# A two-layer attention and mixture kernel: another order in the attention body, one norm on another engine, and a loop in the last stage

## The chip, the cores and the metric

The kernel runs on 1 core of one Trainium2 chip. The metric is the device time of one execution in microseconds (us), the median of several runs.

## The reference, cut to what matters

Four steps over x of 16 batches x 512 rows x 256 features, each with a layernorm ahead of it and a residual add behind it. `ctx` has 64 rows a batch, so an attention has 512 queries and 64 keys, with 16 heads of 16 features.

```python
x = x + _L0_xattn_ref(_layernorm(x), ctx, ctx, ...)            # attention
x = x + _L0_ffn_ref(_layernorm(x), ...)                        # expert-choice mixture, 8 experts, top k tokens each
x = x + _L1_xattn_ref(_layernorm(x), ctx, ctx, masks, ...)     # attention with two masks
x = x + _L1_ffn_ref(_layernorm(x), ...)                        # all 8 experts, weights from a sigmoid and a zone
```

Each attention is softmax(Q K^T / 4) V and an output projection. Everything is float32.

## The kernel before, in words

The program is written engine by engine: every engine has its own list of instructions, in the order written by hand, and the lists meet at semaphores (`wait_ge`, `then_inc`). An instruction that waits holds everything behind it on its engine.

**Numbers in two parts.** A float32 operand of a product is split into a high part and the rest (`_hi`, `_lo`), and `three_passes` (lines 143 to 145) adds three matmuls in PSUM. The high part is a copy by ScalarE, and the low part is a subtraction by VectorE that needs the high part.

**The attention** (`attention`, used for both layers; the second has masks) handles one batch of 512 rows, in four tiles of 128, per body. `batches` runs body 0, then a hardware loop of six rounds with two bodies each, and then the last three bodies. The work of a batch is spread over several bodies. In body `b`, TensorE does:

- `scores(b, 0)`, line 567 to 578: the first 8 heads' transposed scores into banks 2 to 5, less the maxima; it needs `maxT` (`max_ready`), which `maxima_copy` of VectorE makes
- `turn_input(b + 1)`, line 523: 8 transposes of `normed` into banks 0 and 1; then ScalarE's `input_hi` (line 681, `nT_hi`) and VectorE's `input_lo` (line 783, `nT_lo`)
- `outputs(b - 1)`, lines 143 to 145: 24 matmuls of 256 columns with `wo`, into banks 6 and 7; it needs `aT_hi` and `aT_lo` of ScalarE's `attention_hi` (line 719) and VectorE's `attention_lo` (line 822). VectorE's `residual` (line 831) then makes `x_new`
- `scores(b, 1)`: the other 8 heads
- `queries(b + 1)`: 12 matmuls of 512 columns; it needs `nT_lo`. Then `queries_hi` (line 686) and `queries_lo` (line 788)
- per tile `t`: `weighted_values(b, t)`, line 593, 16 matmuls into bank 6 or 7, which VectorE's `normalise` (lines 810 and 812) takes; and `maxima(b + 1, t)`, line 546 (and 549 for the mask), two products into banks 2 and 3, each of which VectorE reduces (line 798) before the bank is written again. Behind tile 1 stands `turn_new(b - 1)`, line 663: 8 transposes of `normed_new`
- `turn_maxima(b + 1)`, line 556; `turn_attention(b)`, line 605; `route(b - 1)`, line 624: 16 matmuls for the router's logits, into bank 7, which VectorE's `router_copy` (line 817) takes

VectorE's `layernorms` (lines 105 to 136, `layernorm_stats`) computes mean and 1/sqrt of two tensors at once: the rows of batch b + 2 (`x_in`) and the new rows of batch b - 1 (`x_new`). `ahead_of_new` and `between` are work of VectorE that is put in the middle of it: `input_lo` and `residual` ahead of the stats of `x_new`, and `queries_lo` between two Newton steps. With `shift` (line 772), ScalarE then norms both tensors: `new_norm` (line 712) and `input_norm` (line 704). The first two batches are normed by VectorE (line 778) ahead of the loop.

**The zone mixture** (`zone_mixture`) takes the last part of the time: per batch and expert 24 matmuls of 512 columns and 24 of 256 columns. A pass of `steps(r, ...)` does two batches. ScalarE and VectorE run passes 1 to 6 as a hardware loop (`Fori`). TensorE has them written out, six copies of the same instructions.

Of the kernel before, what the change touches and what calls it, by code (L numbers as in the profile page):

```python
# [20 lines left out]
ALU = mybir.AluOpType  # L21
# [3 lines left out]
P = 128  # L25
# [29 lines left out]
def after(eng, sem, value):  # L55

    if not isinstance(value, int) or value > 0:
        eng.wait_ge(sem, value)
# [310 lines left out]
def attention(nc, const, kv, psum, src, dst, dst_normed, logits_all):  # L369
# [11 lines left out]
    with ExitStack() as ctx:  # L381
# [16 lines left out]
        aT_hi, aT_lo = sc.sb("aT_hi", [P, KC, S], F32R), sc.sb("aT_lo", [P, KC, S], F32R)  # L398

        stats, mv = sc.sb("stats", [P, 2 * TT, 6]), sc.sb("mv", [P, 2 * TT, 2])  # L400
        rstd, shift = sc.sb("rstd", [P, 2 * TT]), sc.sb("shift", [P, 2 * TT])
        tmp = sc.sb("ln_tmp", [P, 2, 2 * TT])
        mask_cur = sc.sb("mask_cur", [P, 2, S], BF16) if masked else None

# [112 lines left out]
        def _(pe):  # L517
# [41 lines left out]
            def scores(b, p, c):  # L559
                if c == 0:  # L560
                    pe.wait_ge(q_lo, done(KC, b, KC))
                    pe.wait_ge(max_ready, b + 1)
                else:
                    pe.wait_ge(exp_done, done(NP, b, c * PAIR_ROWS))
                quarters = [(psum[:, 2 + j, :], slice(j * ROWS, (j + 1) * ROWS), slice(2 * j, 2 * j + 2)) for j in range(PAIR_ROWS)]
                for out, rows, heads in quarters:
                    pe.matmul(out, kb_hi[rows, p, c, heads, :], qT_hi[rows, p, c, :], start=True, stop=False)
                for out, rows, heads in quarters:
                    pe.matmul(out, kb_hi[rows, p, c, heads, :], qT_lo[rows, p, c, :], start=False, stop=False)
                for out, rows, heads in quarters:  # L570
                    pe.matmul(out, kb_lo[rows, p, c, heads, :], qT_hi[rows, p, c, :], start=False, stop=False)
                for out, rows, heads in quarters:
                    m = pe.matmul(out, const["negsel"][rows, c, :], maxT[rows, :], start=False, stop=not masked)
                    if not masked:
                        m.then_inc(st_made, 1)
                if masked:
                    for out, rows, heads in quarters:
                        pe.matmul(out, const["keysel"][:, 0:2, :], mask_cur[:, p, :], start=False, stop=True).then_inc(st_made, 1)  # L578
# [29 lines left out]
            def outputs(b):  # L608
                pe.wait_ge(a_lo, done(KC, b, KC))
                for t in range(TT):  # L610
                    if t == 2:
                        after(pe, lg_out, b)
                    for c in range(KC):
                        rows = slice(t * P, (t + 1) * P)
                        m = three_passes(pe, psum[:, 6 + t // 2, (t % 2) * D:(t % 2 + 1) * D], aT_hi[:, c, rows], aT_lo[:, c, rows],
                                         kv["wo_hi"][:, c, :], kv["wo_lo"][:, c, :], c == 0, c == KC - 1)
                    if t % 2:
                        m.then_inc(o_made, 1)

            def route(b):  # L620
                pe.wait_ge(new_out, b + 1)
                for t in range(TT):
                    for c in range(KC):
                        m = pe.matmul(psum[:, 7, t * PE_COLS:(t + 1) * PE_COLS], newT[:, c, t * P:(t + 1) * P], kv["wr"][:, c, :],
                                      start=(c == 0), stop=(c == KC - 1))
                m.then_inc(lg_made, 1)

# [2 lines left out]
            def body(b, p, half):  # L630
                nxt = there(b + 1)
                scores(b, p, 0)
                if nxt:
                    turn_input(b + 1, 1 - p)
                if there(b - 1):
                    outputs(b - 1)
                scores(b, p, 1)
                if nxt:
                    queries(b + 1, 1 - p)
                for t in range(TT):  # L640
                    weighted_values(b, p, t)
                    if nxt:
                        maxima(b + 1, 1 - p, [t])
                    if t == 1 and there(b - 1):
                        if nxt:
                            pe.wait_ge(q_lo, done(KC, b + 1, KC))
                        else:
                            pe.wait_ge(a_lo, done(KC, b, 0))
                        turn_new(b - 1, 1 - p)
                if nxt:  # L650
                    turn_maxima(b + 1)
                turn_attention(b)
                if there(b - 1):
                    route(b - 1)

            def turn_new(b, p):
                pe.wait_ge(norm_out, done(TT, b, TT))
# [8 lines left out]
            def close(n):  # L666
                outputs(n - 1)
                turn_new(n - 1, 1)
                route(n - 1)
            turn_input(0, 0)  # L670
            queries(0, 0)
            maxima(0, 0, range(TT))
# [4 lines left out]
        def _(act):  # L677
# [19 lines left out]
                after(act, lg_made, b)  # L697
                act.activation(newT[:, :, :], psum[:, 0:KC, :], ACT.Copy).then_inc(new_out, 1)

            def input_norm(b, p):  # L700
                act.wait_ge(shifted, b - 1)
                after(act, turned, b)
                for t in range(TT):
                    act.activation(normed[:, t, :], x_in[:, p, t, :], ACT.Identity, bias=shift[:, t:t + 1],
                                   scale=rstd[:, t:t + 1]).then_inc(norm_in, 1)

            def new_norm(b, p, half):
                act.wait_ge(shifted, b + 2)
                after(act, stored[p], half * (16 * STORES))
                after(act, new_turned, b)  # L710
                for t in range(TT):
                    act.activation(normed_new[:, p, t, :], x_new[:, p, t, :], ACT.Identity, bias=shift[:, TT + t:TT + t + 1],
                                   scale=rstd[:, TT + t:TT + t + 1]).then_inc(norm_out, 1)

            def attention_hi(b):
# [5 lines left out]
            def body(b, p, half):  # L721
                exps(b, range(0, 4))
                if there(b + 1):
                    input_hi(b + 1, 1 - p)
                exps(b, range(4, 8))
                if there(b + 1):
                    queries_hi(b + 1, 1 - p)
                if there(b - 1):
                    new_norm(b - 1, 1 - p, half + p - 1)
                if there(b + 2):  # L730
                    input_norm(b + 2, p)
                if there(b - 1):
                    new_copy(b - 1)
                attention_hi(b)

# [8 lines left out]
        def _(dve):  # L744
# [8 lines left out]
            def layernorms(b, p, half, ahead_of_new=None, between=None):  # L753

                ahead, new = there(b + 2), there(b - 1)

                def before_input():
                    dve.wait_ge(x_loaded[p], half * 16 + 32)
                    after(dve, norm_in, done(TT, b + 2, 0))

                def before_new():
                    ahead_of_new()
                    dve.wait_ge(x_ready, done(KC, b - 1, KC))
                    after(dve, norm_out, done(TT, b - 1, 0))

                kinds = [(x_in[:, p, :, :], 0, before_input)] * ahead + [(x_new[:, 1 - p, :, :], 1, before_new)] * new
                xs, parts, before = zip(*kinds)
                steps = ln_steps(len(xs))
                layernorm_stats(dve, xs, parts, stats, mv, rstd, tmp, ln, ln_start(b), passed, before, between)
                dve.wait_ge(ln, ln_start(b) + steps)  # L770
                cols = slice(0 if ahead else TT, 2 * TT if new else TT)
                dve.scalar_tensor_tensor(shift[:, cols], mv[:, cols, 0], -1.0, rstd[:, cols], ALU.mult, ALU.mult).then_inc(shifted, 1)

            def input_norm(b, p, tiles=range(TT), col=0):
                if 0 in tiles:
# [38 lines left out]

            def router_copy(b):
                dve.wait_ge(lg_made, b + 1)
                dve.tensor_copy(logits_all[:, bass.ds(b * TT, TT), :], psum[:, 7, 0:TT * PE_COLS].rearrange("p (t e) -> p t e", e=PE_COLS)[:, :, 0:8]).then_inc(lg_out, 1)

            def attention_lo(b):
                for c in range(KC):  # L820
# [13 lines left out]
            def body(b, p, half):  # L834
# [2 lines left out]
                    mask_of(b + 1, 1 - p)  # L837

                def ahead_of_new():
                    if nxt:  # L840
                        input_lo(b + 1)
                    if there(b - 1):
                        residual(b - 1, 1 - p, half + p - 1)

                def between():
                    if nxt:
# [5 lines left out]
                    ahead_of_new()  # L852
                    between()
                for t in range(TT):
                    normalise(b, t)
                    if nxt:
                        maxima(b + 1, [t])
                if nxt:
                    maxima_copy(b + 1)
                attention_lo(b)  # L860
                if there(b - 1):
                    router_copy(b - 1)

            def close(n):
                layernorms(n, 0, B // 2, lambda: residual(n - 1, 1, B // 2 - 1))
# [720 lines left out]
def zone_mixture(nc, const, psum, logits, temperature, x, x_normed, w_gate, w_up, w_down, out):  # L1586
# [6 lines left out]
    with ExitStack() as ctx:  # L1593
# [79 lines left out]
        def _(pe):  # L1673
# [50 lines left out]
            turn(0, 0, 0)  # L1724
            gate_up(0, 0, 0, True)
            steps(0, False, True)
            for r in range(1, LAST):
                steps(r, False, False)
            steps(LAST, True, False)

# [215 lines left out]
```

## Time and profile before

| | |
|---|---|
| median of 3 runs | 2527.97 us (2525.43 to 2529.4) |
| the profiled execution | 2527.97 us |
| its span, first to last instruction | 2526.4 us |
| TensorE busy | 2272.7 us, 90% |
| VectorE busy | 1462.2 us, 58% |
| ScalarE busy | 861.7 us, 34% |
| mean granted TensorE clock | 0.953 |

The span is one execution as the hardware profiler recorded it. PE is TensorE, DVE is VectorE, ACT is ScalarE, POOL is GpSimd, PEld TensorE's weight load. A row of a timeline has the start in us from the span's start, the duration in us, engine, line, operation, the tensors (out<-in), shapes and the number of instructions merged; in square brackets stands the engine's idle time before it and what ended that. Durations of matmuls overlap, since they are pipelined: what a group costs is the distance to the start of the next. A row by stretch has the stretch, its length, the busy time and count of PE, PEld, DVE, ACT and POOL, the clock granted to TensorE as a share, the DMA share and GB/s. A DMA queue's row has packets, MB and the time that its packets took as a share of 16 engines over the stretch.

### The profile page before, as it was taken

What the parts mean: (1) busy time and instruction counts of PE and PEld (TensorE: products, weight loads), DVE (VectorE), ACT (ScalarE), POOL (GpSimd) and SP (SyncE); (2) the same over time, 40 slices, a digit from 0 to 9 for tenths busy, and PEclk for the clock granted to TensorE, in tenths of its full rate; (3) what the DMA queues carried; (4) which work ended last, traced back from release to release, by engine and by line L of the source; (5) the groups of instructions that cost most, each with busy time, mean ns of one, the idle gap of its engine ahead of it and who ended that gap; (6) DMA issues with size and microseconds to landing.
All of it is one profiled execution on the core that took longest, in us unless ns stands there. A gap on an engine that the chain in (4) does not pass through costs nothing. (4 is left out here: it accounts for less than half of the span.)

```text
span 2526.4 us, 39469 instructions
## 1 busy us (share of the span) xinstructions
PE 2272.7 (90%) x14663; PEld 1960.2 (78%) x14663; DVE 1462.2 (58%) x3129; ACT 861.7 (34%) x1210; POOL 464.8 (18%) x413
## 2 busy tenths in 40 slices
PE   5888888565899976999999599999999999999999
PEld 3677777543788874877877588888888888888888
DVE  5777777475554526767776485545454545454444
ACT  1454544202444422444444342222222222222222
POOL 3122222200666542222221220000000000000000
PEclk8999999775899997999999799999999999999999
DMA  2021211200444330111211310000000000000000
GB/s 71 26 75 50 75 50 59 73 4 23 108 97 94 65 45 23 68 58 56 69 50 43 127 32 26 25 26 26 26 26 26 26 26 26 26 25 26 24 9 11
DMA packets 117497, 114.85 MB, mean 45 GB/s; under 512 B 15440, under 2 KB 114320, under 8 KB 117392
## 3 DMA queue, kind: packets, MB, share of 16 engines
q1 hardware_dynamic: 105104, 96.29, 12.0%
q0 software_dynamic: 12288, 17.05, 4.1%
q8 instruction: 79, 1.29, 0.2%
q14 instruction: 26, 0.21, 0.0%
HBM read 62.72 MB, written 50.59 MB: 45 GB/s over the span
## 5 line engine op out<-in xcount | busy, mean ns | idle before, releaser
L1802 DVE TENSOR_TENSOR zmix_hid<-zmix_act_gate,psum 128x1024 f32<-128x1024 f32 x128 | 156.3, 1221 | 389.8 <-issue 359.3
L143 PE MATMUL psum<-zmix_wd_hi,zmix_hid_hi 128*128 128x256 f32 x1024 | 289.6, 283 | 1.9 <-DVE zmix_acc L1793 1.7
L145 PE MATMUL psum<-zmix_wd_hi,zmix_hid_lo 128*128 128x256 f32 x1024 | 290.1, 283 | 0.0
L144 PE MATMUL psum<-zmix_wd_lo,zmix_hid_hi 128*128 128x256 f32 x1024 | 290.0, 283 | 0.0
L1746 ACT ACTIVATE zmix_act_gate<-psum 128x1024 f32<-128x1024 f32 x128 | 131.8, 1029 | 403.2 <-PE psum L145 403.2
L1754 ACT ACTIVATE zmix_hid_hi<-zmix_hid 128x1024 fp32r<-128x1024 f32 x128 | 135.5, 1059 | 383.8 <-PE psum L145 285.7
L593 PEld LDWEIGHTS psum<-att_v_cur,att_probs 128*128 128x128 f32 x2048 | 247.4, 193 | 9.5 <-ACT att_probs L693 3.6
L593 PE MATMUL psum<-att_v_cur,att_probs 128*128 128x96 f32 x2048 | 247.2, 275 | 2.7 <-ACT att_probs L693 2.7
L1807 DVE TENSOR_TENSOR zmix_hid_lo<-zmix_hid,zmix_hid_hi 128x1024 fp32r<-128x1024 f32 x128 | 158.7, 1240 | 135.1 <-ACT zmix_hid_hi L1754 134.2
L143 PE MATMUL psum<-zmix_xT_hi,zmix_wg_hi 128*128 128x512 f32 x512 | 203.3, 397 | 12.0 <-DVE zmix_xT_lo L1782 12.0
L1793 DVE SCALAR_TENSOR_TENSOR zmix_acc<-psum,zmix_weight,zmix_acc 128x256 f32<-128x256 f32 x512 | 211.8, 476 | 1.6 <-PE psum L145 1.6
L143 PEld LDWEIGHTS psum<-zmix_wd_hi,zmix_hid_hi 128*128 128x128 f32 x1024 | 196.2, 192 | 7.6 <-DVE zmix_hid_lo L1807 1.9
L144 PE MATMUL psum<-zmix_xT_lo,zmix_wg_hi 128*128 128x512 f32 x512 | 201.8, 394 | 0.0
L145 PE MATMUL psum<-zmix_xT_hi,zmix_wg_lo 128*128 128x512 f32 x512 | 200.3, 391 | 0.0
L144 PEld LDWEIGHTS psum<-zmix_wd_lo,zmix_hid_hi 128*128 128x128 f32 x1024 | 196.2, 192 | 4.8
L143 PE MATMUL psum<-zmix_xT_hi,zmix_wu_hi 128*128 128x512 f32 x512 | 199.4, 389 | 0.0
L145 PE MATMUL psum<-zmix_xT_hi,zmix_wu_lo 128*128 128x512 f32 x512 | 199.4, 389 | 0.0
L144 PE MATMUL psum<-zmix_xT_lo,zmix_wu_hi 128*128 128x512 f32 x512 | 199.3, 389 | 0.0
L145 PEld LDWEIGHTS psum<-zmix_wd_hi,zmix_hid_lo 128*128 128x128 f32 x1024 | 196.2, 192 | 0.0
L693 ACT ACTIVATE att_probs<-psum 128x512 f32<-128x512 f32 x256 | 132.2, 604 | 148.7 <-PE psum L578 82.6
L798 DVE TENSOR_REDUCE att_s_max<-psum 128x8 f32<-128x512 f32 x256 | 163.8, 681 | 0.7 <-PE psum L549 0.7
L546 PE MATMUL psum<-att_kb_hi,att_qT_hi 128*128 128x512 f32 x256 | 110.4, 485 | 18.3 <-DVE att_s_max L798 15.1
(285 smaller groups left out, 4754.3 us busy)
## 6 DMA issues: line engine op xcount, KB each, us to landing
x<-att_x_new SPq DMA_DIRECT2D x32, 512.0 KB, 2.9
att_x_in<-in_x SPq DMA_DIRECT2D x16, 512.0 KB, 3.8
rows<-att_normed_new SPq DMA_DIRECT2D x16, 512.0 KB, 3.0
att_x_in<-x SPq DMA_DIRECT2D x16, 512.0 KB, 3.9
normed<-att_normed_new SPq DMA_DIRECT2D x16, 512.0 KB, 2.9
zmix_xn<-normed SPq DMA_DIRECT2D x16, 512.0 KB, 4.7
zmix_acc<-x SPq DMA_DIRECT2D x16, 512.0 KB, 4.4
out_x<-zmix_acc SPq DMA_DIRECT2D x16, 512.0 KB, 3.2
```

The lines of the kernel that those rows point to most:

```text
L143: pe.matmul(out, st_hi, mv_hi, start=first, stop=False)
L144: pe.matmul(out, st_hi, mv_lo, start=False, stop=False)
L145: return pe.matmul(out, st_lo, mv_hi, start=False, stop=last)
L546: m = pe.matmul(psum[:, 2 + c, :], qT_hi[:, p, c, t * P:(t + 1) * P], kb_hi[:, p, c, :, :], start=True, stop=not masked)
L593: m = pe.matmul(psum[:, 6 + t % 2, cols], probs[:, j, t * P:(t + 1) * P], v_cur[:, p, cols], start=True, stop=True)
L693: act.activation(probs[:, j, :], psum[:, 2 + j % PAIR_ROWS, :], ACT.Exp, scale=DH ** -0.5).then_inc(exp_done, 1)
L798: dve.tensor_reduce(s_max[:, t, :, 2 * c:2 * c + 2], s, AX.X, ALU.max).then_inc(s_taken, 1)
L1746: act.activation(act_gate[:, :, :], psum[:, 0:2, :], ACT.Silu).then_inc(gate_out, 1)
L1754: act.activation(hid_hi[:, e % 2, :, :], hid[:, :, :], ACT.Copy).then_inc(hi_made, 1)
L1793: dve.scalar_tensor_tensor(acc[:, p, t, :], psum[:, 4 + t // 2, (t % 2) * D:(t % 2 + 1) * D], weight[:, bass.ds(b * TT + t, 1), e], acc[:, ...
L1802: dve.tensor_tensor(hid[:, :, :], act_gate[:, :, :], psum[:, 2:4, :], ALU.mult).then_inc(up_out, 1)
L1807: dve.tensor_tensor(hid_lo[:, e % 2, :, :], hid[:, :, :], hid_hi[:, e % 2, :, :].bitcast(F32), ALU.subtract).then_inc(lo_made, 1)
```

## The change

Three edits:

1. The norm of the input rows of batch b + 2 goes from ScalarE (`input_norm`, four activations a batch) to VectorE (its own `input_norm`, four `tensor_scalar` a batch, one behind each `normalise(b, t)`). `shift` is then needed for the new rows alone and becomes `shift2`, half as wide.
2. The order in the attention body. TensorE: `outputs(b - 1)` ahead of `turn_input(b + 1)`; `maxima` ahead of `weighted_values` in each tile; `route(b - 1)` ahead of `turn_maxima` and `turn_attention`, with bank 4 in place of bank 7. VectorE: `residual` ahead of `input_lo`, `maxima` ahead of `normalise` in each tile, `router_copy` ahead of `maxima_copy` and `attention_lo`.
3. TensorE's passes 1 to 6 of the zone mixture become a hardware loop.

```diff
@@ TensorE, scores @@
                     pe.wait_ge(max_ready, b + 1)
+                    after(pe, lg_out, b - 1)
@@ TensorE, outputs @@
                 for t in range(TT):
-                    if t == 2:
-                        after(pe, lg_out, b)
@@ TensorE, route @@
-            def route(b):
+            def route(b, last):
                 pe.wait_ge(new_out, b + 1)
+                if not last:
+                    pe.wait_ge(exp_done, done(NP, b + 1, NP))
...
-                        m = pe.matmul(psum[:, 7, t * PE_COLS:(t + 1) * PE_COLS], newT[:, c, t * P:(t + 1) * P], kv["wr"][:, c, :],
+                        m = pe.matmul(psum[:, 4, t * PE_COLS:(t + 1) * PE_COLS], newT[:, c, t * P:(t + 1) * P], kv["wr"][:, c, :],
@@ TensorE, body @@
                 scores(b, p, 0)
+                if there(b - 1):
+                    outputs(b - 1)
                 if nxt:
                     turn_input(b + 1, 1 - p)
-                if there(b - 1):
-                    outputs(b - 1)
                 scores(b, p, 1)
...
                 for t in range(TT):
-                    weighted_values(b, p, t)
                     if nxt:
                         maxima(b + 1, 1 - p, [t])
+                    weighted_values(b, p, t)
...
+                if there(b - 1):
+                    route(b - 1, not nxt)
                 if nxt:
                     turn_maxima(b + 1)
                 turn_attention(b)
-                if there(b - 1):
-                    route(b - 1)
@@ ScalarE @@
-            def input_norm(b, p):
-                act.wait_ge(shifted, b - 1)
-                after(act, turned, b)
-                for t in range(TT):
-                    act.activation(normed[:, t, :], x_in[:, p, t, :], ACT.Identity, bias=shift[:, t:t + 1],
-                                   scale=rstd[:, t:t + 1]).then_inc(norm_in, 1)
...
-                if there(b + 2):
-                    input_norm(b + 2, p)
-                if there(b - 1):
                     new_copy(b - 1)
@@ VectorE @@
-                cols = slice(0 if ahead else TT, 2 * TT if new else TT)
-                dve.scalar_tensor_tensor(shift[:, cols], mv[:, cols, 0], -1.0, rstd[:, cols], ALU.mult, ALU.mult).then_inc(shifted, 1)
+                if new:
+                    dve.scalar_tensor_tensor(shift2[:, :], mv[:, TT:, 0], -1.0, rstd[:, TT:], ALU.mult, ALU.mult).then_inc(shifted, 1)
...
                 def ahead_of_new():
+                    if there(b - 1):
+                        residual(b - 1, 1 - p, half + p - 1)
                     if nxt:
                         input_lo(b + 1)
-                    if there(b - 1):
-                        residual(b - 1, 1 - p, half + p - 1)
...
                 for t in range(TT):
-                    normalise(b, t)
                     if nxt:
                         maxima(b + 1, [t])
+                    normalise(b, t)
+                    if there(b + 2):
+                        input_norm(b + 2, p, [t])
+                if there(b - 1):
+                    router_copy(b - 1)
                 if nxt:
                     maxima_copy(b + 1)
                 attention_lo(b)
-                if there(b - 1):
-                    router_copy(b - 1)
@@ TensorE, zone mixture @@
             steps(0, False, True)
-            for r in range(1, LAST):
+            with pe.Fori(1, LAST) as r:
                 steps(r, False, False)
             steps(LAST, True, False)
```

## Rows read from the trace of the kernel before

**Rows 1.** The groups by line, and line 778 by itself (min/median/max ns).
```profile
L704 ACT ACTIVATE att_normed<-att_x_in,att_shift,att_rstd 128x256 f32<-128x256 f32 x112 | 57.7, 586 | 0.0
...
L778 DVE TENSOR_SCALAR att_normed<-att_x_in,att_mv,att_rstd x16: 403/408/411, 52.8 to 966.6; 128x256 f32<-128x256 f32 x16
```

**Rows 2.** Busy time by stretch: first attention, second attention, zone mixture.
```profile
220.69:271.56 50.87, 45.61 (x369) 39.94 (x368) 37.74 (x109) 24.69 (x44) 13.65 (x12) 1.00 0.19 62
1110.48:1164.09 53.61, 51.50 (x401) 42.65 (x400) 38.26 (x111) 24.88 (x44) 13.61 (x12) 1.00 0.17 59
1436.00:2526.00 1090.00, 1084.04 (x6264) 959.74 (x6264) 558.90 (x831) 296.71 (x296) 25.35 (x18) 1.00 0.08 25
```

**Rows 3.** The timeline of TensorE in one batch of the first attention.
```profile
222.66 0.36 PE L143 MATMUL psum<-att_wo_hi,att_aT_hi 128*128 128x256 f32 x1
...
225.66 0.53 PE L567 MATMUL psum<-att_qT_hi,att_kb_hi 32*128 32x512 f32 x4
...
226.81 0.50 PE L143 MATMUL psum<-att_nT_hi,att_wq_hi 128*128 128x512 f32 x1
...
229.68 1.92 PE L593 MATMUL psum<-att_v_cur,att_probs 128*128 128x96 f32 x16
231.38 0.70 PE L546 MATMUL psum<-att_kb_hi,att_qT_hi 128*128 128x512 f32 x2
231.92 1.92 PE L593 MATMUL psum<-att_v_cur,att_probs 128*128 128x96 f32 x16
234.84 1.10 PE L546 MATMUL psum<-att_kb_hi,att_qT_hi 128*128 128x512 f32 x2 [1.00 <-DVE att_s_max L798]
...
236.68 1.92 PE L593 MATMUL psum<-att_v_cur,att_probs 128*128 128x96 f32 x16
...
242.86 0.66 PE L556 MATMUL psum<-main_ident,att_s_max 128*128 128x128 f32 x4 [1.51 <-DVE att_s_max L798]
243.35 1.04 PE L605 MATMUL psum<-main_ident,att_att 128*128 128x128 f32 x8
244.23 1.92 PE L624 MATMUL psum<-att_wr_sb,att_newT 128*128 128x96 f32 x16
246.08 0.51 PE L567 MATMUL psum<-att_qT_hi,att_kb_hi 32*128 32x512 f32 x4
```

**Rows 4.** The timeline of ScalarE in the same batch.
```profile
223.84 1.06 ACT L681 ACTIVATE att_nT_hi<-psum 128x1024 fp32r<-128x1024 f32 x1
...
229.88 0.69 ACT L686 ACTIVATE att_qT_hi<-psum,att_bq_col 128x512 fp32r<-128x512 f32 x1 [0.35 <-PE psum L145]
...
244.43 1.09 ACT L719 ACTIVATE att_aT_hi<-psum 128x512 fp32r<-128x512 f32 x2 [5.92 <-PE psum L605]
```

**Rows 5.** The timeline of VectorE in the same batch.
```profile
224.93 1.23 DVE L783 TENSOR_TENSOR att_nT_lo<-psum,att_nT_hi 128x1024 fp32r<-128x1024 f32 x1 [2.38 <-ACT att_nT_hi L681]
226.07 1.28 DVE L831 TENSOR_TENSOR att_x_new<-psum,att_x_bias 128x512 f32<-128x512 f32 x2
227.38 1.41 DVE L105 BATCH_NORM_STATS2 att_stats<-att_x_new 128x6 f32<-128x256 f32 x4
...
233.47 0.26 DVE L810 RECIPROCAL att_recip<-psum 128x16 f32<-128x16 f32 x1
...
234.10 1.28 DVE L798 TENSOR_REDUCE att_s_max<-psum 128x8 f32<-128x512 f32 x2
...
245.06 1.29 DVE L822 TENSOR_TENSOR att_aT_lo<-psum,att_aT_hi 128x512 fp32r<-128x512 f32 x2 [0.81 <-ACT att_aT_hi L719]
```

**Rows 6.** The timeline of TensorE in the second attention, with the mask.
```profile
1147.95 1.92 PE L593 MATMUL psum<-att_v_cur,att_probs 128*128 128x96 f32 x16
...
1150.66 1.92 PE L593 MATMUL psum<-att_v_cur,att_probs 128*128 128x96 f32 x16
```

**Rows 7.** Instruction fetch queue, 640 to 711 us, then 1569 to 1704 us.
```profile
q8 instruction: 4, 0.07, 0.4%
...
q8 instruction: 6, 0.10, 0.3%
```

More of the change, by code:

```diff
@@ L400, in attention @@
         stats, mv = sc.sb("stats", [P, 2 * TT, 6]), sc.sb("mv", [P, 2 * TT, 2])
-        rstd, shift = sc.sb("rstd", [P, 2 * TT]), sc.sb("shift", [P, 2 * TT])
+        rstd, shift2 = sc.sb("rstd", [P, 2 * TT]), sc.sb("shift2", [P, TT])
         tmp = sc.sb("ln_tmp", [P, 2, 2 * TT])
@@ L668, in close @@
                 turn_new(n - 1, 1)
-                route(n - 1)
+                route(n - 1, True)
             turn_input(0, 0)
@@ L698, in new_copy @@
                 act.activation(newT[:, :, :], psum[:, 0:KC, :], ACT.Copy).then_inc(new_out, 1)
-            def input_norm(b, p):
-                act.wait_ge(shifted, b - 1)
-                after(act, turned, b)
-                for t in range(TT):
-                    act.activation(normed[:, t, :], x_in[:, p, t, :], ACT.Identity, bias=shift[:, t:t + 1],
-                                   scale=rstd[:, t:t + 1]).then_inc(norm_in, 1)
             def new_norm(b, p, half):
-                act.wait_ge(shifted, b + 2)
+                act.wait_ge(shifted, b + 1)
                 after(act, stored[p], half * (16 * STORES))
@@ L711, in new_norm @@
                 for t in range(TT):
-                    act.activation(normed_new[:, p, t, :], x_new[:, p, t, :], ACT.Identity, bias=shift[:, TT + t:TT + t + 1],
+                    act.activation(normed_new[:, p, t, :], x_new[:, p, t, :], ACT.Identity, bias=shift2[:, t:t + 1],
                                    scale=rstd[:, TT + t:TT + t + 1]).then_inc(norm_out, 1)
@@ L816, in router_copy @@
                 dve.wait_ge(lg_made, b + 1)
-                dve.tensor_copy(logits_all[:, bass.ds(b * TT, TT), :], psum[:, 7, 0:TT * PE_COLS].rearrange("p (t e) -> p t e", e=PE_COLS)[:, :, 0:8]).then_inc(lg_out, 1)
+                dve.tensor_copy(logits_all[:, bass.ds(b * TT, TT), :], psum[:, 4, 0:TT * PE_COLS].rearrange("p (t e) -> p t e", e=PE_COLS)[:, :, 0:8]).then_inc(lg_out, 1)
             def attention_lo(b):
```

## The prediction, on record before the changed kernel ran

> **What bounds the kernel now.** I read the profile in five steps. First the busy shares by stretch [rows 2]: the stretches are two bodies of the first attention's loop (from one `scores(b, 0)` to the second after it), two of the second attention's, and the whole zone mixture. In the zone mixture TensorE is busy 1084.0 of 1090.0 us, so nothing but its own stream counts there. In the attentions it is busy 45.6 of 50.87 us and 51.5 of 53.61 us: nearly the bound, with 2.6 and 1.1 us of idle time a batch. One batch takes 50.87 / 2 = 25.4 us and 53.61 / 2 = 26.8 us. Second, TensorE's own timeline of one batch of the first attention [rows 3]: the reader is to see the order of the groups and two waits, 1.00 us ahead of the second pair of `maxima` matmuls (231.92 to 234.84 holds 1.70 us of `weighted_values` and then this wait) and 1.51 us ahead of `turn_maxima`, both on VectorE's `s_max`. Third and fourth, ScalarE and VectorE in the same batch [rows 4, 5], which say when the inputs of each TensorE group exist. Fifth, the same groups with the mask [rows 6] and the instruction fetches [rows 7]. The clock granted in all three stretches is 1.00.
>
> The point of the reading: per batch TensorE is busy 22.8 us of 25.4 in the first attention. The reorder changes no matmul. It can gain at most the waits, and it loses wherever a group is put directly behind the thing it depends on.
>
> **Part 1, input norm from ScalarE to VectorE.** Off ScalarE go four activations of 586 ns a batch; onto VectorE come four subtract-and-scale operations, whose form VectorE already runs at 403 to 411 ns [rows 1]: 1.6 us a batch. ScalarE gains nothing that anybody waits for: after `newT` it idles until `turn_attention` ends. On VectorE each addition lies behind `normalise(t)` in the tile loop. A tile costs it 0.63 us for `normalise` (233.47 to 234.10) and 1.28 us for two reductions [rows 5], with the addition 2.3 us at most, against 2.24 us of TensorE per tile (229.68 to 231.92) [rows 3]. Over four tiles that is 0.3 us late at worst, and TensorE's 0.9 us of `turn_new` and 1.85 us of `route` lie in between: cost 0, and 0.3 us a batch if that cover is gone. The narrower `shift2` saves nothing visible.
>
> **Part 2, the order in the attention body.** I walk one batch in the new order with the old durations. Zero is the first matmul of `turn_maxima`. In the first attention:
>
> - `a_lo` is complete 3.49 us after zero (245.06 + 1.29 - 242.86) [rows 3, 5]. That interval holds `turn_maxima`, `turn_attention`, `a_hi`, `a_lo`. Before, `route`, `scores(b, 0)` and `turn_input` stood between `turn_attention` and `outputs` and hid it. Now only `scores(b, 0)` does, about 1.15 us like the second half (225.66 to 226.81), so it ends near 1.4 + 1.15 = 2.5, and `outputs` waits about 1.0 us, to 3.54.
> - `outputs` 3.00 us (222.66 to 225.66): 6.54.
> - `turn_input`, now behind it, to ScalarE's read: 1.08 us, as from the first attention transpose to `a_hi` (243.35 to 244.43) [rows 3, 4]: 7.62.
> - `nT_hi` until `nT_lo` starts, 1.09 (223.84 to 224.93) [rows 4, 5]: 8.71. `nT_lo` until the next VectorE instruction, 1.14 (224.93 to 226.07): 9.85. `queries` can start at about 8.71 + 1.23 + 0.04 = 9.98, while TensorE was ready at 6.54 + 0.88 + 1.15 = 8.57: a new wait of 1.4 us. Before, `nT_lo` was made under `outputs`.
> - `residual` is earlier than `input_lo` now and hidden in the wait for it. From the stats of `x_new` to the end of the Newton steps 6.09 us (227.38 to 233.47) [rows 5]: 15.94.
> - First `maxima` reduction until TensorE's second pair starts, 0.74 (234.10 to 234.84): 16.68. The other way to this point: `queries` 2.87 us, `q_hi` 0.20 + 0.69 behind it [rows 3, 4], then `maxima(0)` and `weighted_values(0)` 2.24: 9.98 + 2.87 + 0.89 + 2.24 = 15.98. It holds another wait, 0.9 us, since `maxima(0)` now stands directly behind `queries`, but is 0.7 us shorter, so VectorE's way decides. (`queries_lo`, within the 6.09 us, needs the same `q_hi` at about 13.7, near the end of that stretch; it comes just in time or a little late.)
> - Second `maxima` pair and `turn_new` 1.84 (234.84 to 236.68), `weighted_values(1)` 1.70, two more tiles 2 x 2.24, `route` 1.85 (244.23 to 246.08) [rows 3]: 26.55, where the next `turn_maxima` starts. Its old wait of 1.51 is gone, as `weighted_values(3)` and `route` cover the last reductions.
>
> New period 26.55 against 25.44: **+1.1 us**. `router_copy` ahead of `maxima_copy` follows `route`, so it is done before `turn_maxima` ends; bank 4 for the logits costs nothing, as the exponentials that read it are those that `weighted_values` of this batch has waited for already.
>
> In the second attention the walk is the same to 16.68. Behind it a tile costs 2.71 instead of 2.24 (1147.95 to 1150.66) [rows 6], and the second pair is longer by something from 0 to 0.47, since part of it lies under the wait in it; I take 0.3. 16.68 + 2.14 + 1.70 + 5.42 + 1.85 = 27.8 against 26.8: **+1.0 us**. With the mask, `scores(b, 0)` is longer and hides most of `a_lo`, but `a_lo`, not `scores`, carries the chain.
>
> Bodies 1 to 14 have the whole pattern; body 0 has no `outputs` and loses a wait, body 15 and the close gain one; I set these two against each other. 14 x (1.1 + 1.0) = **+29 us**. Bounds from the rows: each of the seven joints may be off by 0.05 us and the `maxima` pair by 0.3, so 0.7 to 1.5 us a batch, 20 to 42 us; a second, longer path of which I know nothing would only add.
>
> **Part 3, the zone mixture's loop on TensorE.** Six copies of the body become one that jumps back five times. No matmul goes. Register waits and the jump are work of TensorE's sequencer, and the attention loops have them already: one batch with a jump in it, 220.69 to 246.08, takes 25.39 us and two take 50.87 [rows 2, 3], so the jump costs nothing there. The fetches [rows 7]: the mixture of experts read four blocks in the window that is its first pass, 640 to 711 us, and the view of the next two passes (712 to 856) has no such queue; so a loop over at least four blocks (0.07 MB) is kept. The zone mixture's body is longer: six blocks, 0.10 MB, in 135 us. If it is kept too: 0. If not, each jump waits for a block: 0.3% of 16 engines over 135 us is 6.5 us for six, 1.1 us each, and two of them, with the restart, are at most 2.4 us: 5 to 12 us for five jumps. I take 0, because every loop in this trace is kept.
> The Trainium skill (Runtime: NRT & Kernel Launch, Instruction fetch mechanics) says that a taken branch whose target lies outside the current two-page window forces a fetch, and that kernels prefer full unrolling for this reason. By that rule all five jumps would pay what the refetch rival below pays, 5 to 12 us on the sum. The trace disagrees for TensorE as far as four pages go; the same section gives TensorE 128 KiB, which 0.10 MB would just fit.
>
> **The sum.** The profiled execution took 2527.97 us, which is also the median, 1.6 us over its span of 2526.4. 2528 + 29 + 0 = **2557 us**.
>
> **Rivals.**
> - *Faster: the removed waits are what counts.* The 1.51 us and most of the 1.00 us go in the first attention and 1.1 us in the second, and nothing comes back: 14 x (2.3 + 1.1) = 48, 2480 us. It decides if `a_lo` is complete by the end of `scores(b, 0)` and `nT_lo` within `scores(b, 1)` after the transposes, 1.15 us. For it: TensorE is the busiest engine and both old waits are on a reduction that is now issued earlier. Against it: 1.08 + 1.09 + 1.23 - 0.88 = 2.5 us between the end of `turn_input` and `nT_lo`, from rows.
> - *Refetch:* part 3 pays 1 to 2.4 us at each jump, on top of the attention's loss: 2562 to 2569.
> - *No change:* added and removed waits cancel to within 0.18 us a batch (5 us over 28), 2523 to 2533. It needs another 0.9 us of cover that I have overlooked, for instance if the stats chain of 6.09 us ran faster without ScalarE's answer in its middle.
> - *Half of it:* the walk is 0.5 us a batch too long: 2534 to 2545.
>
> **Chances.** Forecast 0.60 (2546 to 2568, its own range); refetch 0.14; half 0.06; no change 0.07; faster 0.13. Against 0.2% (5 us, about what this measurement can tell from no change): slower 0.60 + 0.14 + 0.06 = 0.80, same 0.07, faster 0.13. The range 2533 to 2574 holds all cases of a loss and leaves out 0.20.
>
> **What would show it.** In the changed profile, the first attention: two bodies take 53.1 us instead of 50.87; TensorE's idle time ahead of `outputs` is about 1.0 us and put down to `a_lo`, ahead of `queries` 1.4 us and put down to `nT_lo`, ahead of the first `maxima` 0.9 us and put down to `q_hi`; none is left ahead of `turn_maxima`. In the second attention: 55.6 instead of 53.61, with hardly a wait ahead of `outputs`. The zone mixture: TensorE's busy time and the length of a pass of 135.2 us unchanged, its instruction fetches gone after the first pass; if they stay, the refetch has happened, and the gap at each jump is its price. The prediction is wrong if `queries` doesn't wait, or if the waits come but another one of the old ones was longer than its row says.

## The result, and the profile after

| | before | after |
|---|---|---|
| median of 4 runs beside each other | 2528.68 us (2525.43 to 2534.01) | 2586.08 us (2585.46 to 2589.61) |
| profiled execution | 2527.97 us | 2586.27 us |
| span | 2526.4 us | 2584.7 us |

The ratio is 1.0228, with an interval of 1.0207 to 1.0248: slower by 57 us, 12 us above the upper end of the range. The top of the page of the changed kernel:

```profile
span 2584.7 us, 39614 instructions
...
PE 2290.4 (89%) x14663; PEld 1963.9 (76%) x14663; DVE 1523.9 (59%) x3239; ACT 814.6 (32%) x1098; POOL 466.0 (18%) x413
```

I cut both spans at the same places. The 58.3 us of difference are: the first attention +14.8, the second +12.1, the zone mixture +28.0, the setup -2.2, and +5.6 in the stretch between the two attentions, whose code is untouched. That last stretch took between 530.8 and 541.7 us over all kernels of this study (534.8 in the kernel before, 540.4 in the changed one), so it scatters by more than its share here, and I explain nothing by it.

**The attentions.** The changed kernel by stretch (start and end, length, busy time and count of PE, PEld, DVE, ACT, POOL, granted clock, DMA share, GB/s): two bodies of the first attention, two of the second, then two passes of the zone mixture's new loop.

```profile
223.38:276.16 52.78, 45.85 (x369) 39.95 (x368) 42.18 (x116) 21.41 (x36) 13.64 (x13) 1.00 0.19 60
1132.32:1187.53 55.21, 52.59 (x405) 42.26 (x404) 42.69 (x118) 21.45 (x36) 13.71 (x13) 1.00 0.17 57
1742.22:1883.46 141.24, 137.29 (x786) 121.07 (x785) 66.55 (x99) 35.23 (x34) 0.00 (x0) 0.99 0.08 23
1883.46:2024.04 140.58, 136.90 (x786) 120.82 (x785) 66.54 (x99) 35.23 (x34) 0.00 (x0) 0.99 0.08 23
```

Against [rows 2], TensorE's busy time in the first attention hardly moves (45.61 to 45.85 us), and the two bodies grow from 50.87 to 52.78 us: 26.4 us a batch. The second goes from 53.61 to 55.21, 27.6 a batch. In the first attention what is added is idle time. In the second the records put only 0.5 of the 1.6 us of two bodies down as idle and the rest as busy (51.50 to 52.59 us), but the ends of matmuls are modelled, and the distances between groups say which ones wait there, as given below. TensorE's timeline in one batch of the first attention, from the end of `turn_maxima` to the next `turn_attention`, answers to [rows 3]:

```profile
222.38 1.04 PE L606 MATMUL psum<-main_ident,att_att 128*128 128x128 f32 x8
223.38 0.51 PE L568 MATMUL psum<-att_qT_hi,att_kb_hi 32*128 32x512 f32 x4
...
225.51 0.39 PE L143 MATMUL psum<-att_wo_hi,att_aT_hi 128*128 128x256 f32 x1 [0.93 <-DVE att_aT_lo L813]
...
228.45 1.03 PE L523 MATMUL psum<-main_ident,att_normed 128*128 128x128 f32 x8
...
231.94 0.50 PE L143 MATMUL psum<-att_nT_hi,att_wq_hi 128*128 128x512 f32 x1 [1.33 <-DVE att_nT_lo L774]
...
235.81 0.72 PE L546 MATMUL psum<-att_kb_hi,att_qT_hi 128*128 128x512 f32 x2 [0.85 <-ACT att_qT_hi L687]
...
238.54 1.10 PE L546 MATMUL psum<-att_kb_hi,att_qT_hi 128*128 128x512 f32 x2 [0.25 <-DVE att_s_max L789]
...
246.60 1.95 PE L625 MATMUL psum<-att_wr_sb,att_newT 128*128 128x96 f32 x16
248.38 0.60 PE L556 MATMUL psum<-main_ident,att_s_max 128*128 128x128 f32 x4
248.82 1.04 PE L606 MATMUL psum<-main_ident,att_att 128*128 128x128 f32 x8
```

Three waits stand where a group now comes soon after what it depends on: `outputs` waits for `a_lo` (the attention's low part), `queries` for `nT_lo` (the low part of the normed input), the first `maxima` for `q_hi` (the high part of the queries). The wait ahead of `turn_maxima` (1.51 us before) is gone. In the second attention there is no wait for `a_lo`, as the waits of 1110 to 1170 us show (us in total, times, longest):

```profile
PE psum L546 <- ACT att_qT_hi L687: 1.9, 2, 1.1
PE psum L143 <- DVE att_nT_lo L774: 1.1, 3, 0.4
```

By the distances in one batch there, the second half of `scores` with the wait behind it takes 2.53 us (1110.81 to 1113.34) and not 1.83 (1116.32 to 1118.15 in the kernel before), and `queries` with the wait behind it 3.90 us (1113.34 to 1117.23) and not 2.99 (1118.15 to 1121.13). So 0.7 and 0.9 us are added, and the old wait of 1.06 us ahead of `turn_maxima` is gone.

**The zone mixture.** Half of the loss is here. Two batches took 135.24 us, written out; in the stretches above a pass takes 141.24 and 140.58. One batch of a pass always takes 67.62 us; the other has the jump back in it, and over the five jumps it takes 73.62, 72.96, 74.14, 73.19 and 72.95 us: 5.3 to 6.5 us a jump, 28.8 in all. The waits of TensorE in this stage, 1440 to 2583 us, name no semaphore for them:

```profile
PE psum L145 <- issue: 11.2, 5, 2.6
...
PE psum L143 <- issue: 7.0, 5, 1.6
```

Five and five of them: two gaps at each jump. TensorE's timeline around the first jump:

```profile
1744.14 0.28 PE L145 MATMUL psum<-zmix_wd_hi,zmix_hid_lo 128*128 128x256 f32 x1
1745.74 0.49 PE L143 MATMUL psum<-zmix_xT_hi,zmix_wg_hi 128*128 128x512 f32 x1 [1.32 <-issue]
1746.07 0.39 PE L144 MATMUL psum<-zmix_xT_lo,zmix_wg_hi 128*128 128x512 f32 x1
...
1749.09 0.39 PE L145 MATMUL psum<-zmix_xT_hi,zmix_wg_lo 128*128 128x512 f32 x1 [2.63 <-issue]
1749.32 0.55 PE L143 MATMUL psum<-zmix_xT_hi,zmix_wg_hi 128*128 128x512 f32 x1
1749.66 0.63 PE L144 MATMUL psum<-zmix_xT_lo,zmix_wg_hi 128*128 128x512 f32 x1
```

And the same place by stretch:

```profile
1746.47:1749.00 2.53, 0.00 (x0) 0.00 (x0) 0.40 (x2) 0.00 (x0) 0.00 (x0) 1.00 0.41 132
1749.40:1752.80 3.40, 3.40 (x10) 2.66 (x9) 0.00 (x0) 0.00 (x0) 0.00 (x0) 0.50 0.87 243
```

The first gap makes a distance of 1.60 us out of 0.12 (1.5 us more), the second 3.02 out of about 0.23 (2.8 more), and then the granted clock is 0.50, the 1.2 GHz level, for 3.40 us, in which the matmuls stand some 0.43 us apart instead of 0.23: about eight of them, 1.6 us. Together 5.9 of the 6.0 us of this jump. The clock falls after TensorE has stood still twice, for 1.32 and 2.63 us. That the gaps are instruction fetches is what the DMA queues show, for 1742 to 2447 us (packets, MB, share), against no such row where a loop is kept (below):

```profile
q8 instruction: 45, 0.74, 0.4%
```

45 fetches over five passes, nine a pass. Fetches in a row cost nothing: written out, TensorE reads six blocks in 135 us [rows 7], and its batches take 67.62 us. It is the two at each jump that it stands still for. TensorE's branch instruction shows it too (PEldq is the sequencer that issues TensorE's work; ns, min/median/max over six executions, of which the shortest is the exit from the loop):

```profile
L1720 PEldq COMPARE_BRANCH  x6: 83/3334/3621, 1742.2 to 2447.2; - x6
```

At the first jump the branch starts at 1742.22 us and ends 3.34 us later. The fetch of its target's block starts at 1743.21 us and takes 0.93 us; the matmuls issued before the branch run on beside it until 1744.14 us, and the next one starts at 1745.74, 1.6 us behind the fetch's end. The fetch of the following block starts at 1746.30 us and takes 1.36 us, and the matmul that needs it starts at 1749.09, 1.4 us behind its end. So both gaps have the same cause: from a fetch's start to the matmul behind it 2.5 and 2.8 us pass. The second gap is the longer one because only two matmuls stand ahead of it, where those already issued cover the first microsecond of the first. The prediction named this picture ("if they stay, the refetch has happened, and the gap at each jump is its price").

### The profile page after: what moved, and what is told of

It reads as the page before. It is cut to its first block and busy times, and to the rows that moved or that the text cites. A ratio compares the mean times of both kernels' runs of the same rounds, so it can differ in the third digit from the quotient of the medians.

```text
span 2584.7 us, 39614 instructions
## 1 busy us (share of the span) xinstructions
PE 2290.4 (89%) x14663; PEld 1963.9 (76%) x14663; DVE 1523.9 (59%) x3239; ACT 814.6 (32%) x1098; POOL 466.0 (18%) x413
## 5 line engine op out<-in xcount | busy, mean ns | idle before, releaser
L143 PE MATMUL psum<-zmix_xT_hi,zmix_wg_hi 128*128 128x512 f32 x512 | 206.3, 403 | 19.1 <-DVE zmix_xT_lo L1775 12.1
```

Source lines behind the costliest of these rows:

```text
L143: pe.matmul(out, st_hi, mv_hi, start=first, stop=False)
```

## The experiments

Twelve kernels. First the three edits and the parts of the second were separated, then the loop.

**The loop taken out of the changed kernel.**

```diff
-            with pe.Fori(1, LAST) as r:
+            for r in range(1, LAST):
                 steps(r, False, False)
```

> The changed kernel with TensorE's passes of the zone mixture written out again. Theory J (the jumps cost about 28 us by themselves, the attention bodies the rest): about 2557 us, two bodies of the first attention 52.8 us, two of the second 55.2, a pass of the zone mixture 135.2 us and no gap in it. Rival O (the whole loss comes from the attention's new order, and what is seen in the zone mixture follows from it, for instance through the granted clock): stays above 2575 us.

Measured: 2556.09 us (2553.13 to 2561.03), ratio 1.0105 (1.0076 to 1.0134). The batches of the attentions take 26.40 and 27.60 us as in the changed kernel, and in the zone mixture all take 67.62. So the loop costs 30 us of the 57, and the attentions do what the forecast said.

**The loop alone, in the kernel before** (the same edit the other way round).

> The kernel before with only the hardware loop on TensorE in the zone mixture. Theory J: 2528 + 28 = about 2556 us; each of five jumps with a gap and a drop of the granted clock behind it, 5.3 to 6.5 us each, and five pairs of extra fetches. Rival O: 2528 to 2534 us. My forecast's own part 3 said 0, its refetch rival 5 to 12 us.

Measured: 2545.98 us, ratio 1.0062 (1.0043 to 1.0081). A miss in size: slower, but by 16 us, not 28. Its jumps cost 3.72, 5.85, 3.66, 2.66 and 2.70 us. The waits of its zone mixture, 1600 to 2540 us:

```profile
PE psum L143 <- issue: 8.0, 5, 1.8
PE psum L144 <- issue: 2.8, 3, 1.0
```

The first gap is about as long as in the changed kernel (1.6 us a jump against 1.4), the second is shorter (1.0 us at most against 2.6) and shows at three jumps only. The clock fell to 0.50 behind the first three jumps and not behind the last two, which are the two cheapest. The loop's instructions are the same; what differs is how many instructions stand ahead of it on TensorE. From this came theory S: the place of the loop sets the price.

**The norm alone, on VectorE.** `input_norm` leaves ScalarE, and in the kernel before VectorE gets:

```diff
                         maxima(b + 1, [t])
+                    if there(b + 2):
+                        input_norm(b + 2, p, [t])
```

> The kernel before with only the norm of the input rows moved to VectorE, behind maxima in each tile. Theory of the walk: VectorE waits for weighted_values(2) and (3) anyway, so 2528 us, within 3. Rival V (VectorE is the bound in the tile loop): 4 x 0.34 us a batch, up to 28 x 1.4 = 38 us slower.

Measured: 2529.23 us, ratio 0.9999 (0.9986 to 1.0011); 25.45 and 26.80 us a batch. Nothing, as taken.

**The early `route` alone**, with bank 4 and the early `router_copy`:

```diff
+                if there(b - 1):
+                    route(b - 1, not nxt)
                 if nxt:
                     turn_maxima(b + 1)
                 turn_attention(b)
-                if there(b - 1):
-                    route(b - 1)
```

> The kernel before with only route ahead of turn_maxima and turn_attention (bank 4), and router_copy ahead of maxima_copy. Theory of the walk: the wait ahead of turn_maxima is covered and outputs waits only 0.1 us for a_lo, since turn_input still lies in between: first attention 23.7 us a batch instead of 25.4, second 25.7 instead of 26.8, so about 2490 us. Rival C (whatever is taken off that wait comes back as the wait for a_lo, as in the changed kernel): 2525 to 2535 us.

Measured: 2495.19 us (2491.71 to 2495.49), ratio 0.9864 (0.9836 to 0.9891); 23.90 and 25.75 us a batch, so 1.5 and 1.05 us less than before. It beats both kernels. It is 5 us above what was expected, of which 14 x (0.20 + 0.05) = 3.5 us are in the attentions. There stands a wait that my walk had not: `turn_input` comes into the banks from which `a_lo` is still being made. The waits of 200 to 260 us:

```profile
PE psum L523 <- DVE att_aT_lo L823: 2.0, 2, 1.0
PE psum L546 <- DVE att_s_max L799: 0.5, 3, 0.2
```

`route` covers the last reductions now, but it no longer stands between `turn_attention` and `turn_input`, where it hid `a_lo`: 1.0 us shows there.

**The early `route` with the norm.**

> b3_route_only with the input norm on VectorE as well, behind maxima in each tile; with a2_input_first, a3_values_first and a1_unrolled it makes the square of the two other reorders. Theory W: the early route has used up VectorE's slack ahead of turn_maxima, and the norm of tile 3, which took 1.16 us in the changed kernel where GpSimd works beside it and not 0.40, delays maxima_copy by about 0.2 us a batch: 2495 to 2501 us. Rival V (VectorE is now the bound in the tile loop): 1.4 us a batch and more, 2530.

Measured: 2496.87 us (2495.05 to 2499.62), ratio 0.9874 (0.9856 to 0.9892); 23.91 and 25.76 a batch. The norm costs nothing here either, where fewer waits are left to hide it.

**The changed kernel, written out, with `turn_input` ahead of `outputs` again** (and `input_lo` ahead of `residual`):

```diff
                 scores(b, p, 0)
-                if there(b - 1):
-                    outputs(b - 1)
                 if nxt:
                     turn_input(b + 1, 1 - p)
+                if there(b - 1):
+                    outputs(b - 1)
```

> a1_unrolled with turn_input ahead of outputs and input_lo ahead of residual again; maxima first and the early route stay. Theory W (the walk of one batch): turn_input, not outputs, now takes the wait for a_lo, nT_lo is made under outputs, queries does not wait; VectorE's chain is about 1.5 us shorter: first attention 24.9 us a batch, second 26.2, in all 2513 us, some 43 below a1_unrolled. Rival M (the loss is the maxima order): stays within 10 us of 2556.

Measured: 2527.44 us (2523.49 to 2532.92), ratio 0.999 (0.998 to 1.000). The first attention did what the walk said, 24.98 us a batch; the second took 26.97 instead of 26.2. The waits of 1110 to 1170 us show why:

```profile
PE psum L546 <- ACT att_qT_hi L687: 1.9, 2, 1.1
```

With the mask TensorE's own way is the longer one, and the wait for `q_hi` ahead of the first `maxima` is paid in full. 14 x 0.77 is 11 us of the miss of 14.

**The changed kernel, written out, with `weighted_values` ahead of `maxima` again** (and `normalise` ahead of the reductions):

```diff
                 for t in range(TT):
+                    weighted_values(b, p, t)
                     if nxt:
                         maxima(b + 1, 1 - p, [t])
-                    weighted_values(b, p, t)
```

> a1_unrolled with weighted_values ahead of maxima in each tile again, on TensorE and VectorE (normalise first); outputs first and the early route stay. Theory W: queries still waits for nT_lo, 1.4 us, but q_hi is made under weighted_values(0): first attention 25.5 us a batch, second 26.7, in all 2527 us. Rival M (the maxima order is the whole loss): as fast as b3_route_only, 2495.

Measured: 2523.75 us (2518.74 to 2533.34), ratio 0.9979 (0.9965 to 0.9993); 25.3 and 26.43 a batch, 0.2 and 0.3 less than expected. The waits of 200 to 260 us:

```profile
PE psum L143 <- DVE att_nT_lo L774: 4.0, 3, 1.3
PE psum L143 <- DVE att_aT_lo L813: 1.6, 2, 0.8
PE psum L546 <- DVE att_s_max L789: 0.4, 2, 0.3
```

The wait for `q_hi` is gone, as `weighted_values(0)` stands in it; those for `nT_lo` and `a_lo` stay. The four kernels with the early `route` make a square (all with the norm on VectorE and TensorE written out):

| | `maxima` behind `weighted_values` | `maxima` ahead |
|---|---|---|
| `turn_input` ahead of `outputs` | 2496.87 us | 2527.44 us |
| `outputs` ahead | 2523.75 us | 2556.09 us |

Either of the two moves costs 27 to 31 us, and both cost 59, close to their sum of 57.5. The early `route`, alone, wins 34. The change holds one good reorder and two bad ones. Each of the two moves goes with its counterpart on VectorE; they were not tried on one engine alone.

**Why the loop costs.** Two things are in question: the loop's length, and its place, which waits that are long fulfilled move.

```diff
             steps(0, False, True)
+            for _ in range(40):
+                pe.wait_ge(xT_ready, 1)
             with pe.Fori(1, LAST) as r:
```

> b1_loop_only with 40 waits that are long fulfilled ahead of TensorE's loop, which move the target of the jump by some 40 instructions (2.5 KB). Theory P (a jump stalls once for the block of its target, and once more because the target lies some 20 instructions ahead of the next block's start): the second gap and the drop of the clock go, about 2 us a jump are left, 2538 us. Rival S (a fixed price per jump): gaps and time as in b1_loop_only, 2546.

Measured: 2531.35 us (2528.98 to 2535.26), ratio 1.0003 (0.9994 to 1.0013): both expectations missed. No batch of the loop takes anything but 67.62 us, there is no gap, and no instruction fetch in 1730 to 2380 us. The 40 waits became 20 instructions, 0.106 us apart, with a single distance of 0.26 us between the 17th and the 18th, which fits the edge of a block there: a fetch starts 0.8 us behind it, as it does behind the like distance of 0.26 us among the waits of the changed kernel (below). The place does not set only the price; it sets whether the loop is kept at all. The fetches in the first pass of the loop were, in the kernel with the loop alone (1581 to 1716 us):

```profile
q8 instruction: 7, 0.11, 0.3%
```

and in the one with 40 waits (1584 to 1716 us):

```profile
q8 instruction: 6, 0.10, 0.3%
```

The second window starts 1.2 us behind the loop's start and leaves out the fetch at 1583.21 us. It is the one that belongs to the edge among the waits (1582.18 to 1582.44 us), ahead of the loop: these two rows count the edges that the loop itself crosses, seven and six.

**A shorter loop.** This kernel leaves out experts 6 and 7 of the zone mixture; its time says nothing of the whole.

```diff
-        STEPS = 2 * E
+        STEPS = 2 * EZ
...
-                    for e in range(E):
+                    for e in range(EZ):
```

> b1_loop_only with the zone mixture cut to experts 0 to 5, so that TensorE's loop body is 6/8 as long, about 5 blocks of instructions. It leaves out the last two experts and their weights. Theory K (TensorE keeps as many blocks as a loop spans up to a limit, and the full body is over it): no gap over 0.5 us and no fetches in passes 2 to 6, all pairs of batches equally long. Rival S (any jump over more than a few blocks pays): gaps of 1.6 us or more and a fetch at each of five jumps.

Measured, one run: 2275.99 us; every batch 50.94 us, no gap, no instruction fetch after the first pass, five in it.

**The 40 waits in the changed kernel.**

> The changed kernel itself with 40 waits that are long fulfilled ahead of TensorE's loop; c1_shifted showed that they become 20 instructions of 0.1 us. Theory B (the loop is kept if it spans seven blocks of instructions, and read again if it spans eight, which it did because it began some 20 instructions or fewer ahead of a block's end): no fetch and no gap from the first jump on, 2586 - 28 = 2558 us, the same as a1_unrolled. Rival N (c1_shifted was saved by something else, such as the pause that the waits make): fetches and gaps as in the changed kernel, 2586.

Measured: 2555.79 us (2552.25 to 2561.03), ratio 1.0107 (1.0084 to 1.013), the same as with TensorE written out. Twenty instructions ahead of the loop take away the 30 us. Its branch takes 0.2 us in place of 3.3 (first row), and by stretch (second row) its loop is 675.00 us of unbroken work at full clock:

```profile
L1722 PEldq COMPARE_BRANCH  x6: 76/207/211, 1741.1 to 2417.3; - x6
...
1745.00:2420.00 675.00, 675.00 (x3916) 598.48 (x3915) 331.64 (x488) 176.16 (x170) 0.00 (x0) 1.00 0.08 23
```

**More waits ahead of the loop**, 240 and 450 in place of 40, in the kernel with the loop alone, to see whether the loop is kept for good or only at some places. They became 120 and 225 instructions, and cost once, in the pass in which they stand.

> c1_shifted with 240 waits (120 instructions, about 13 us once) in place of 40: the loop now begins some 100 instructions, 0.4 of a block, behind a block's start, and its 6.3 to 6.4 blocks still end in the seventh. Theory B: kept, no gap in any pass. Rival F (only a loop that begins right at a block's start is kept): fetches and gaps at each jump.

Measured, one run: 2538.95 us, of which 13 are the waits themselves; kept, no gap.

> The same with 450 waits (225 instructions, about 24 us once): the loop begins 0.8 of a block behind a block's start and ends in the eighth. Theory B: read again from the first jump on, a fetch at each jump and one per block in each pass, about 1.6 us of gap at each jump; the second gap is shorter or gone, since the next block starts some 50 instructions behind the target and not 10 to 20. Rival N: kept, since the pause ahead of the loop is longer than in c1_shifted.

Measured, one run: 2565.71 us, of which 25 are the waits themselves. The loop is read again: seven fetches in the first pass, and these waits in 1640 to 2562 us:

```profile
PE psum L143 <- issue: 8.1, 5, 1.9
```

One gap at each jump and no second one; the jumps cost 1.85, 1.72, 3.75, 2.01 and 1.62 us.

**What follows.** Instructions come in blocks of 0.016 MB (0.10 MB in six fetches). In the seven kernels with the loop, what it does goes by the number of fetches in its first pass, counted by the edges that lie in the loop. Seven were seen in the three that read it again, five or six in the four that kept it. With the block in which the loop starts, which is there already, that is eight blocks against seven or fewer. The loop fills between six and seven blocks, so it touches seven or eight, by where in a block it starts: shifts of 20 and 120 instructions from just ahead of an edge are kept, a shift of 225 is near the next edge and is not. The Trainium skill (Runtime: NRT & Kernel Launch, Instruction fetch mechanics) gives TensorE 128 KiB in blocks of 16 KiB with 256 instructions. That makes eight blocks, and the runs fit it if one of the eight is always the one being fetched, which no run shows by itself. Its other rule, that a target outside the current two pages is fetched, does not hold for TensorE here: seven blocks were kept.

When it is read again, every jump costs a gap of 1.3 to 1.9 us, the wait for the target's block. In all 23 gaps of these three kernels the next matmul starts 2.2 to 3.0 us behind the start of a fetch, which itself takes 0.9 to 1.4 us; why another 1.2 to 1.7 us pass behind its end, these runs don't show. How soon the next block is needed sets the second gap: in the changed kernel after two matmuls (2.6 us at most), in the kernel with the loop alone after seven (up to 1.0), and with 225 instructions more there is no second gap. These three places fit; other places were not tried. The clock takes the rest: it was granted at 0.50 for 3.4 to 6.8 us behind each of the changed kernel's jumps and behind three of the five in the kernel with the loop alone, where those jumps cost 3.7 to 5.9 us and the other two 2.7. With 225 instructions more it fell behind one jump, which cost 3.75 us where the others cost 1.6 to 2.0.

## Why the prediction was wrong

**The step that failed is part 3**, the loop on TensorE: "I take 0, because every loop in this trace is kept". It cost 30 us (2586.08 against 2556.09 and 2555.79). The conclusion went further than the rows: that a loop over four blocks is kept says nothing of one over seven or eight. The row for the length was there too [rows 7], and it was read short: "six blocks, 0.10 MB, in 135 us" are six fetches, so six edges crossed and seven blocks touched at least, and eight where it starts late in a block. In the loops that were read again TensorE's branch took 3.3 to 3.9 us, in those that were kept 0.2. Nothing in the trace said that so many are kept, and nothing that they are not; the rival got a chance of 0.14, and deserved more.

**The price of its rival was also too small.** 1 to 2.4 us a jump was forecast, from the time that one or two fetches take in the queue; 5.3 to 6.5 were measured. The fetches at the jumps took 0.9 to 1.4 us each in the queue, as estimated, but TensorE waits longer than that, since its next matmul comes only 1.2 to 1.7 us behind the fetch's end: 1.5 and 2.8 us more than the normal distance at the first jump. And the clock at 0.50 afterwards, 1.6 us there, was not in the price. Priced at the measured 29 us, the rival would have stood at 2586, outside my range, which went to 2574.

**Part 1 at 0: right.** 0.9999 and 23.91 against 23.90 us a batch.

**Part 2 in the first attention: right in size, and in the place of its waits.** From the start of `turn_maxima` (221.95 in the batch shown) `outputs` starts at 3.56 us (forecast 3.54), `queries` at 9.99 (9.98), the second pair of `maxima` at 16.59 (16.68), the next `turn_maxima` at 26.4 (26.55). The waits are 0.93, 1.33 and 0.85 us against 1.0, 1.4 and 0.9. Only the last of the four was smaller than said, 0.25 instead of 0.7 (0.5 by the distance, 2.17 us for a `weighted_values` group of 1.70): VectorE's way and TensorE's own are closer together than 0.7 us. 14 x 0.96 is 13.4 of the 14.8 us.

**Part 2 in the second attention: the size right, the reason not.** 27.60 against 27.8 a batch. But the chain from `a_lo` through VectorE to the reductions doesn't carry it: `outputs` and the second pair of `maxima` don't wait, and `queries` waits 0.4 us at most (0.7 by the distance) and not 1.4. TensorE's own way, with that wait and the one of up to 1.1 us for `q_hi`, decides. The kernel with `turn_input` first showed it, where the same walk gave 26.2 and 26.97 came.

**The sum over the attentions** was 29 us. Measured: 14.8 + 12.1 = 26.9, and 27 from the kernel that is written out (2556.09 against 2529.57). The rival *faster* had its place too, in a part that I did not price by itself: the early `route` wins 34 us alone. I walked the three reorders as one, which gives nearly the right total and hides that one of them has the other sign.

## What to carry to other kernels

Price each reorder alone before the sum: a group of work gains when it is put into a wait, and loses when it is put directly behind what it reads. The version to keep here is the one with the early `route` alone, 2495.19 us. Before a long run of TensorE's instructions becomes a loop, count the fetches of one pass: where they come near the largest loop that was seen to be kept, the loop's place decides, and a shift by 20 instructions can take away or bring 30 us, so look for gaps at the jump that no semaphore ends.

## What the runs showed of the hardware that was not expected

**A loop that is kept costs nothing measurable.** With the 40 waits the kernel takes 1.0003 of the time before (0.9994 to 1.0013), with five jumps in it. Consecutive waits on one semaphore are merged in pairs: 40 of them are 20 instructions.

**The norm on VectorE is held up by GpSimd.** The new line takes 0.40 us in most cases and up to 1.175. VectorE's timeline, then GpSimd's, in the same batch of the changed kernel:

```profile
245.17 0.40 DVE L769 TENSOR_SCALAR att_normed<-att_x_in,att_mv,att_rstd 128x256 f32<-128x256 f32 x1
...
247.43 1.16 DVE L769 TENSOR_SCALAR att_normed<-att_x_in,att_mv,att_rstd 128x256 f32<-128x256 f32 x1
```

```profile
247.40 1.04 POOL L503 TENSOR_TENSOR att_kb_hi<-att_kT_hi,main_headmask 128x512 fp32r<-128x512 f32 x1
```

28 of 128 take 1.0 us or more, and these are the ones that start while such an operation of GpSimd runs; the other 100 meet none and take 0.42 us at most. The slow one shown starts 0.03 us behind GpSimd's operation and ends 0.15 us behind its end at 248.44; all 28 end 0.15 us behind it. The Trainium skill (SBUF — State Buffer, "SBUF: two separate sides") says that VectorE and GpSimd share a pair of ports under an exclusive lock: of a VectorE operation in a two-port mode and one of GpSimd, the one that starts first has them for its whole instruction, and the other is blocked. The trace agrees, since in all 28 cases the VectorE operation starts second and ends only once GpSimd's has. It costs nothing here, as `route` lies over it.
